# The part between two quantized feed-forwards: one layer norm for two, statistics tile by tile, convolution from PSUM, a logarithm series on GpSimd, another order

### What is the reference?

```python
x = x + 0.5 * ffn(_layernorm(x))              # fp4 feed-forward, eps 1e-5
x = x + attn(_layernorm(x))                   # the block between
x = x + 0.5 * ffn(_layernorm(x))

def attn(x):                                  # x is already one layer norm of the stream
    x = x + mamba2(layernorm(x, ln1_w, ln1_b), ...)
    x = x + mlp(layernorm(x, ln2_w, ln2_b), ...)

def mamba2(x):
    z, xBC, dt_raw = split(x @ in_proj_w.T)   # 512, 640, 8 columns
    dt = softplus(dt_raw + dt_bias)
    xBC = silu(sum(conv_w[:, k] * pad(xBC)[:, k:k + L] for k in range(4)) + conv_b)
    A = -exp(A_log); dA = exp(dt * A)
    ...                                       # scan over tokens, gate with silu(z), norm, out_proj
```

### What was edited?

The two norms are computed from one pair of statistics. With m and v the mean and variance of a tile's row, the first norm has mean 0 and variance v / (v + eps), so both together are (x - m) / sqrt(v (1 + eps) + eps^2) up to the order of the terms. Statistics are taken for each tile as soon as the feed-forward has written it. ScalarE writes m - x and scales it; the sign is taken back by -ln1_w. ln1 is applied in PSUM, and the high and low parts are made from there. The residual A (the first norm alone) is scaled after the first chunk's front. The three taps are added from the product's PSUM bank; the first three columns of the own half get their terms from a small sum made on GpSimd. The in_proj products go to three banks. The softplus series runs on GpSimd, with its start and one reciprocal on VectorE and its exponential on ScalarE. The order of the stages is another, and the last splits of the MLP's weights come after the first chunk's front.

```diff
-        def norm_stats_dve(dve, chain, source, tiles):
+        def norm_stats_dve(dve, h, source, tiles):
             for t in range(tiles.start, tiles.stop):
                 ins = dve.bn_stats(stats[:, t, :], source[:, t, :])
             ins.then_inc(ln_chain, 1)
-            dve.wait_ge(ln_chain, chain)
+            dve.wait_ge(ln_chain, TILES + h + 1)
             for t in range(tiles.start, tiles.stop):
                 ins = dve.bn_aggr(mv[:, t, :], stats[:, t, :])
             ins.then_inc(st_ready, 1)
-
-        def norm_apply_dve(dve, n, source, tiles, to):
-            dve.wait_ge(rs_ready, n + 1)
-            for t in range(tiles.start, tiles.stop):
-                ins = dve.tensor_scalar(to[:, t, :], source[:, t, :], mv[:, t, 0:1], rstd[:, t:t + 1], ALU.subtract, ALU.mult)
-            return ins
...
+        def exponent_act(act):
+            act.wait_ge(const_ready, 2)
+            act.activation(a_root[:, :], alog[:, :], ACT.Exp, scale=0.5).then_inc(const_ready, 1)
+            act.wait_ge(const_ready, 3)
+            act.activation(minus_root[:, :], a_root[:, :], ACT.Copy, scale=-1.0).then_inc(const_ready, 1)
+
+
+        def stats_dve(dve, t):
+            dve.wait_ge(res_ready, t + 1)
+            dve.bn_stats(stats[:, t, :], X[:, t, :]).then_inc(ln_chain, 1)
+            dve.wait_ge(ln_chain, t + 1)
+            dve.bn_aggr(mv[:, t, :], stats[:, t, :]).then_inc(st_ready, 1)
 
         def batch(b):
             g, a, e = BATCHES[b]
-            return g, X[:, g * GROUP:(g + 1) * GROUP, :], slice(a, e)
-
-        def first_norm_dve(dve, b):
-            g, x_group, tiles = batch(b)
-            if b == 0:
-
-                dve.wait_ge(w_turned_ready, 2 * J)
-                dve.memset(raw[:, :, 0:TAPS - 1], 0.0).then_inc(halo_ready, 1)
-            else:
-
-                dve.wait_ge(m_xn_ready, b)
-            dve.wait_ge(res_ready, g * GROUP + tiles.stop)
-            norm_stats_dve(dve, 3 * b + 1, x_group, tiles)
-
-        def second_norm_dve(dve, b):
-            g, x_group, tiles = batch(b)
-            norm_apply_dve(dve, 2 * b, x_group, tiles, A).then_inc(ln_chain, 1)
-            dve.wait_ge(ln_chain, 3 * b + 2)
-            norm_stats_dve(dve, 3 * b + 3, A, tiles)
-
-        def m_norm_dve(dve, b):
-            if b > 0:
-
-                dve.wait_ge(m_xt_ready, KD)
-            norm_apply_dve(dve, 2 * b + 1, A, batch(b)[2], m_xn).then_inc(m_xn_ready, 1)
+            return g, range(a, e), slice(g * GROUP + a, g * GROUP + e)
+
+        def root_pool(pool, b):
+
+            _, _, tiles = batch(b)
+            pool.wait_ge(st_ready, tiles.stop)
+            pool.tensor_scalar(ve[:, tiles], mv[:, tiles, 1], 1.0 + EPS, EPS * EPS, ALU.mult, ALU.add).then_inc(ve_done, 1)
+            pool.wait_ge(ve_done, b + 1)
+            pool.tensor_tensor(rstd[:, tiles], ve[:, tiles], neg_half[:, 0:1].to_broadcast([P, tiles.stop - tiles.start]),
+                               ALU.pow).then_inc(rs_ready, 1)
+
+        def once_root_pool(pool, b):
+            _, own, tiles = batch(b)
+            count = len(own)
+            pool.tensor_tensor(once_ve[:, own[0]:own[-1] + 1], mv[:, tiles, 1], eps[:, 0:1].to_broadcast([P, count]), ALU.add)\
+                .then_inc(once_ve_done, 1)
+            pool.wait_ge(once_ve_done, b)
+            pool.tensor_tensor(once_rstd[:, own[0]:own[-1] + 1], once_ve[:, own[0]:own[-1] + 1],
+                               neg_half[:, 0:1].to_broadcast([P, count]), ALU.pow).then_inc(once_rs_ready, 1)
+
+        def centred(t):
+
+            return m_xn[:, t, :] if t < GROUP else A[:, t - GROUP, :]
+
+        def normed(b, t):
+            return m_xn[:, t, :] if b == 0 else own_xn[:, t, :]
+
+        def centre_act(act, t):
+            if t == 0:
+
+                act.wait_ge(w_turned_ready, 2 * J)
+            act.wait_ge(st_ready, t + 1)
+            act.activation(centred(t), X[:, t, :], ACT.Identity, scale=-1.0, bias=mv[:, t, 0:1]).then_inc(m_centred_ready, 1)
+
+        def scale_act(act, b):
+            g, in_group, tiles = batch(b)
+            act.wait_ge(rs_ready, b + 1)
+            act.wait_ge(m_centred_ready, tiles.stop)
+            for t in in_group:
+                m = act.activation(normed(b, t), centred(g * GROUP + t), ACT.Copy, scale=rstd[:, g * GROUP + t:g * GROUP + t + 1])
+            m.then_inc(m_xn_ready, 1)
+
+        def once_act(act, b):
+
+            act.wait_ge(once_rs_ready, b)
+            for t in batch(b)[1]:
+                m = act.activation(A[:, t, :], A[:, t, :], ACT.Copy, scale=once_rstd[:, t:t + 1])
+            m.then_inc(a_ready, 1)
...
         def m_affine_act(act, b):
             if b == 0:
                 act.wait_ge(const_in, 16 * N_CONST)
-            else:
-
-                act.wait_ge(m_xlo_ready, b * KD)
+                act.activation(minus_ln1[:, :], ln1_wc[:, :], ACT.Copy, scale=-1.0).then_inc(minus_ready, 1)
+                act.wait_ge(minus_ready, 1)
             for kt in range(KD):
                 act.wait_ge(m_xt_ready, b * KD + kt + 1)
-                act.activation(m_xT[:, kt, columns(b)], m_turned(b)[kt][:, columns(b)], ACT.Identity,
-                               scale=ln1_wc[:, kt:kt + 1], bias=ln1_bc[:, kt:kt + 1]).then_inc(m_xa_ready, 1)
+                act.activation(m_turned(b)[kt][:, columns(b)], m_turned(b)[kt][:, columns(b)], ACT.Identity,
+                               scale=minus_ln1[:, kt:kt + 1], bias=ln1_bc[:, kt:kt + 1]).then_inc(m_xa_ready, 1)
 
         def m_split_act(act, b):
             for kt in range(KD):
                 act.wait_ge(m_xa_ready, b * KD + kt + 1)
-                act.activation(m_xT_hi[BATCHES[b][0]][:, kt, columns(b)], m_xT[:, kt, columns(b)], ACT.Copy)\
+                act.activation(m_xT_hi[BATCHES[b][0]][:, kt, columns(b)], m_turned(b)[kt][:, columns(b)], ACT.Copy)\
                    .then_inc(m_xhi_ready, 1)
 
         def m_split_dve(dve, b):
             g = BATCHES[b][0]
             for kt in range(KD):
                 dve.wait_ge(m_xhi_ready, b * KD + kt + 1)
-                dve.tensor_tensor(m_xT_lo[g][:, kt, columns(b)], m_xT[:, kt, columns(b)],
-                                   m_xT_hi[g][:, kt, columns(b)].bitcast(F32), ALU.subtract).then_inc(m_xlo_ready, 1)
+                dve.tensor_tensor(m_xT_lo[g][:, kt, columns(b)], m_turned(b)[kt][:, columns(b)],
+                                  m_xT_hi[g][:, kt, columns(b)].bitcast(F32), ALU.subtract).then_inc(m_xlo_ready, 1)
+
+        def used_bank(g, n):
+            return (ip[0], ip[1], ip[2], ip[0], ip[1])[n] if g == PREFIX else (seg[0], ip[0], ip[1], seg[0], ip[0])[n]
 
         def use_bank(pe, g, n):
-            before = g * CT + n - 1
-            if before > 0:
-                pe.wait_ge(ip_used, before)
+
+            convolved = ((0, 0, 0, 1, 2), (0, CT - 1, CT, CT + 1, CT + 2))[g][n]
+            if convolved > 0:
+                pe.wait_ge(conv_ready, convolved)
             return used_bank(g, n)
...
         def z_pe(pe, t):
-            pe.wait_ge(m_xlo_ready, KD * len(BATCHES))
-            if t == 2:
+            pe.wait_ge(m_xlo_ready, KD * (2 if t < GROUP - 1 else len(BATCHES)))
+            if t < 2:
+
+                pe.wait_ge(res_ready, TILES)
+                pe.wait_ge(hlo_ready, 2 * TILES)
+            elif t == 2:
                 pe.wait_ge(z_used, 1)
-            elif t == 3:
-                pe.wait_ge(ip_used, 2 * CT)
+            else:
+                pe.wait_ge(conv_ready, CT + 3)
...
         def channel_act(act, g, n):
             ct = ORDER[n]
             act.wait_ge(ip_ready, g * CT + n + 1)
-            act.wait_ge(halo_ready, g + 1)
             act.activation(xs[g][:, ct, :], used_bank(g, n), ACT.Identity, bias=cbias[:, ct:ct + 1],
-                           scale=taps[:, ct, TAPS - 1:TAPS])
-            act.activation(raw[:, ct, TAPS - 1:TAPS - 1 + GT], used_bank(g, n), ACT.Copy).then_inc(ip_used, 1)
-
-        def conv_dve(dve, g, n, between):
-            ct = ORDER[n]
+                           scale=taps[:, ct, TAPS - 1:TAPS]).then_inc(ip_used, 1)
+
+        def conv_dve(dve, g, n):
+            ct, bank = ORDER[n], used_bank(g, n)
             ch = Chain(dve, conv_chain, g * CT + n, TAPS - 2)
             dve.wait_ge(ip_used, g * CT + n + 1)
-            for k in range(TAPS - 1):
+            if g == PREFIX:
+                dve.tensor_scalar(halo[:, ct, :], bank[:, GT - (TAPS - 1):GT], carry[:, 0:1], None, ALU.mult)\
+                   .then_inc(halo_ready, 1)
+            else:
+                if n == 0:
+                    dve.wait_ge(halo_chain, 4)
+                dve.tensor_tensor(xs_own[:, ct, 0:TAPS - 1], xs_own[:, ct, 0:TAPS - 1], halo_sum[:, ct, :], ALU.add)\
+                   .then_inc(halo_added, 1)
+                dve.wait_ge(halo_added, n + 1)
+            for k in range(TAPS - 2, -1, -1):
+                back = TAPS - 1 - k
+                if back > 1:
+                    ch.last()
```

(194 more changed lines are left out.)

116 lines of the change are left out of this document (64 added, 52 removed).

### What did one profiled run look like?

How to read it: one execution, slowest core, us unless ns; L and a number is a source line. 1 busy time by engine, 2 the same in 40 slices (tenths; PEclk the granted TensorE clock), 3 DMA queues, 4 the chain that set the end, 5 groups by cost and what they waited for, 6 DMA issues and landing times.

```text
span 291.0 us, 3655 instructions; the slowest of 8 cores (288.1 to 291.0 us)
## 1 busy us (share of the span) xinstructions
PE 225.0 (77%) x1182; PEld 175.6 (60%) x1182; DVE 226.3 (78%) x483; ACT 142.6 (49%) x294; POOL 136.5 (47%) x155
## 2 busy tenths in 40 slices
PE   0038969699999568766796988999878996968785
PEld 0026647578888455642584544765667996656774
DVE  4789999988788988789979968689964476694581
ACT  2235656556655345677139562333453554633442
POOL 2475677568767515326352504565611053332540
PEclk9999998999999979997758897999989997998999
DMA  5997100000000000000000000000000000000001
GB/s 136 297 330 205 21 0 3 1 0 2 0 1 2 0 0 0 0 2 1 1 0 0 18 0 2 0 2 0 0 3 0 1 2 0 1 0 2 0 18 54
DMA packets 8050, 8.07 MB, mean 28 GB/s; under 512 B 2592, under 2 KB 7200, under 8 KB 8032
## 3 DMA queue, kind: packets, MB, share of 16 engines
q1 hardware_dynamic: 7216, 7.06, 8.5%
q10 hardware_dynamic: 816, 0.79, 0.9%
HBM read 7.19 MB, written 0.52 MB: 26 GB/s over the span
## 4 chain that ended last, share of the span: by engine, by line
DVE 43%; PE 23%; POOL 12%; issue 9%; ACT 9%; DMA 2%; SPq 0%; DVEq 0%; POOLq 0%; ACTq 0%
DVE xs_prefix L1146 4%; PE gu L295 4%; PE gu L297 4%; PE gu L296 4%; DVE xs_own L1146 4%; DMA X<-in_L_attn_x 2%; DVE h_room L639 2%; POOL hq L540 2%; DVE h_room L572 2%; POOL hq L543 2%; DVE stats L973 2%; POOL rstd L968 1%; PE hT_ps L302 1%; DVE w L398 1%; POOL m_xT L1316 1%
## 5 line engine op out<-in xcount | busy, mean ns | idle before, releaser
L295 PE MATMUL gu<-gu_hi,f_xT_hi 128*128 128x512 f32 (+1 forms) x72 | 30.8, 428 | 4.4 <-DVE h_room L639 2.6
L296 PE MATMUL gu<-gu_lo,f_xT_hi 128*128 128x512 f32 (+1 forms) x72 | 28.9, 402 | 0.0
L297 PE MATMUL gu<-gu_hi,f_xT_lo 128*128 128x512 f32 (+1 forms) x72 | 28.8, 400 | 0.0
L540 POOL TENSOR_TENSOR hq<-h_magic,h_room 128x704 f32<-128x704 bf16 (+1 forms) x12 | 18.0, 1497 | 22.2 <-DVE h_room L639 22.2
L526 POOL TENSOR_TENSOR xq<-x_magic,f_xn 128x256 f32<-128x256 bf16 x12 | 8.4, 704 | 23.8 <-DVE f_xn L631 23.8
L295 PE MATMUL xd<-dn_hi,hT_hi 128*128 128x256 f32 x60 | 18.6, 310 | 1.3 <-ACT hT_lo L714 0.7
L295 PEld LDWEIGHTS gu<-gu_hi,f_xT_hi 128*128 128x128 f32 x72 | 14.9, 206 | 7.5 <-DVE h_room L639 3.3
L302 PE MATMUL gu<-ident,wq 128*128 128x128 f32 x24 | 5.7, 385 | 16.9 <-POOL wq L413 15.5
L296 PE MATMUL xd<-dn_lo,hT_hi 128*128 128x256 f32 x60 | 17.2, 286 | 0.0
L1146 DVE SCALAR_TENSOR_TENSOR xs_own<-raw,taps,xs_own 128x512 f32<-128x512 f32 x15 | 15.4, 1041 | 2.1 <-ACT raw L1137 1.9
L297 PE MATMUL xd<-dn_hi,hT_lo 128*128 128x256 f32 x60 | 17.1, 285 | 0.0
(11 more groups left out here) (297 smaller groups left out, 800.2 us busy)
## 6 DMA issues: line engine op xcount, KB each, us to landing
in_raw<-in_L_attn_in_proj_w SPq DMA_DIRECT2D x1, 1160.0 KB, 15.1
fc_raw<-in_L_attn_fc_w SPq DMA_DIRECT2D x1, 1024.0 KB, 18.9
pj_raw<-in_L_attn_proj_w SPq DMA_DIRECT2D x1, 1024.0 KB, 20.6
X<-in_L_attn_x ACTq DMA_DIRECT2D x3, 256.0 KB, 14.8
w<-in_L_ffn_w_down SPq DMA_DIRECT2D x2, 352.0 KB, 9.0
out_raw<-in_L_attn_out_proj_w SPq DMA_DIRECT2D x1, 512.0 KB, 16.5
out_x<-X SPq DMA_DIRECT2D x4, 128.0 KB, 1.7
w<-in_L_ffn_w_gate SPq DMA_DIRECT2D x1, 384.0 KB, 4.0
```

The source lines that it names most:

```text
L295: pe.matmul(out, w_hi, m_hi, start=start, stop=False, skip_group_check=shared)
L296: pe.matmul(out, w_hi, m_lo, start=False, stop=False, skip_group_check=shared)
L297: return pe.matmul(out, w_lo, m_hi, start=False, stop=stop, skip_group_check=shared)
L540: pool.tensor_tensor(hq[:, odd, cols], h_magic[:, odd, cols], h[:, odd, cols], ALU.subtract)\
```

### How long did it take before?

| what | us |
| --- | --- |
| time, median of 3 runs | 294.71 (293.46 to 294.92) |
| the profiled execution's own time | 292.75 |
| span of the profiled core, the slowest of 8 | 291.0 (288.1 to 291.0) |
| PE busy | 225.0 (77%) |
| DVE busy | 226.3 (78%) |
| ACT busy | 142.6 (49%) |
| POOL busy | 136.5 (47%) |
| chain that ended last: DVE | 43% |
| chain that ended last: PE | 23% |
| chain that ended last: POOL | 12% |
| chain that ended last: issue, ACT, DMA | 9%, 9%, 2% |

### What happened to the run time?

About level: a run takes 0.46% less time than it did.

The changed kernel takes 292.51 us (median of 7 runs, 291.94 to 292.89) against 294.71 us for the kernel before; the ratio is 0.9954, with a 95% interval of 0.9932 to 0.9975. The two medians are 2.2 us apart (0.7%) and the ratio says 0.5%, where 11.5 us (3.9%) were forecast.

What follows compares the result with a forecast made beforehand. VectorE was taken to set the time between the feed-forwards; of 16.2 us taken off it 12.5 us were counted as gained, less 1 us for the late weight splits: 294.7 - 11.5, about 283 us, range 275 to 291 us.

Steps and rivals of the forecast that it cites:

- about 1 us: After the first front: the weight splits put off until then cost about 1 us later.
- TensorE can absorb 12 to 13 us before it is the bound: Between the feed-forwards: TensorE, idle about 7.5 us in each of two stretches, can take some 12 to 13 us more.
- 12.5 us: Between the feed-forwards: the part of VectorE's 16.2 us relief counted as gained, before 1 us for the splits.
- comes out about even: ScalarE loses raw copies, 4.8 us for eight of ten, and gains the centring and scaling, for no net change.
- three own-half batches: After the feed-forward's last tile: these batches still need that tile, then root, scaling, turning and splitting before TensorE's products.
- VectorE's relief: Between the feed-forwards: second norm's writing 5.2 us, its statistics 1.5 us and 36 softplus steps 9.5 us leave VectorE, together 16.2 us.
- no gain and little loss: The 30 tap steps stay on VectorE, 936 ns each in the prefix half; reading PSUM was expected to change little.
- The rival of the prediction: ScalarE's feed-forward work and GpSimd's series cost 18 us against 16.2 gained, giving 296 us; slower by over 0.5%: 0.08.

### Why was the prediction wrong?

It said 283 us, in a range of 275 to 291, and the kernel took 292.5. The direction was right and the size was not: 2.2 us instead of 11.5.

**The main cause: work placed ahead of the first chunk's norm gives the gain back.** The changed order puts the scaling of the residual (roots on GpSimd, four instructions on ScalarE) and the last four weight splits (high parts on ScalarE, low parts on GpSimd) behind the first front of the scan. With both moved into a gap some 15 us earlier, and nothing else changed, the kernel took 286.3 us instead of 292.5. The prediction counted "about 1 us" for the splits and nothing for the residual's scaling; together they cost 6.2 us (292.5 less 286.3). This term was mis-sized because it was taken without its place. ScalarE works its list in order: once the first chunk's output y was complete, it still waited 1.0 us for the residual's roots, then scaled the residual and made the high parts, 3.7 us together, and so began y's norm 4.7 us late, where it had begun at once in the kernel before. From the first state of the scan to the first chunk's output projection the kernel took 17.7 us instead of 13.1. The next chunk took 13.5 us instead of 9.6: on seven of eight cores TensorE, after it had stood idle for part of the time, ran 7 to 9 us of it at 1.2 GHz instead of 2.4, and on the eighth, where the clock was back in time, the chunk took 10.1 us. With the two moved, these stretches took 13.1 and 9.7 us, and in the next chunk the clock fell on no core. The lead of 8.3 us that this gave at the second chunk's projection was 5.7 us at the last addition: from the one to the other a core took 90.8 us at a mean clock of 0.94, and the same core of the changed kernel 87.6 us at 1.00. Why the clock falls less there after it has fallen more before stays open.

**The second step: "TensorE can absorb 12 to 13 us before it is the bound".** The two windows had 15 us of idle TensorE, and of it the prediction took 12.5 us as won without a wait priced in between. At the first state only 7.3 us had been won. VectorE was freed as forecast and TensorE had time, but ScalarE bound in between. The prediction said of it that it "comes out about even", and by busy time it does (142.6 to 146.9 us). By order it does not: the centring and scaling of the last tile, new on ScalarE, stood behind the exponential's table load and two products, and TensorE waited 4.8 us for them. Moving only the eighth tile's last feed-forward step, 6.5 us earlier, won nothing (293.0 us). Moving also the work on the own batches ahead of the exponential, in the kernel that took 286.3 us, gave 283.6 us and a first state 3.3 us earlier; TensorE began the last batch 3.1 us earlier, and on five of eight cores its clock was higher too (0.95 instead of 0.82 from 125 to 162 us), where it took 34.2 us instead of 36.5 from that start to the first state. That answers to the forecast of 283, but it took two other orders to get there. What is left between 7.3 + 3.3 and the forecast 12.5 us was not taken apart; what TensorE's clock costs in this stretch (0.82 on seven of eight cores of the changed kernel) was in no term of the prediction. The prediction also speaks of three own-half batches; there are two, three own tiles and the last one.

**VectorE's relief: right in kind, too small.** 16.2 us were counted, 26.0 us went. The largest term that was missed is the taps, VectorE's multiply-and-add steps of the convolution. The prediction expected "no gain and little loss" from reading PSUM; the thirty steps took 29.4 us from SBUF (14.0 and 15.4) and 22.4 us from PSUM (30 at a median of 748 ns). VectorE lost 26 us and the kernel 2.2, so most of what was taken off VectorE was not on the path, or came back as the waits above.

**The rival of the prediction** was that extra work of ScalarE in the first feed-forward and GpSimd's long series would cost 18 us. Neither showed: the fifth tile is done at 96.2 us against 95.8 us before (medians of cores), and with ten of seventeen series steps left out in each half the kernel took 293.1 us, no less than with them (292.5).

### What carries over to other kernels?

- When an engine is relieved, ask of every engine that the new code touches what stands ahead of the urgent instruction in its list and what that waits for. Of such a wait, only what outlasts the wait for the urgent input costs (here 1.0 of 5.22 us), but all the work behind it does (3.7 us); a gap some 15 us earlier took the same work without delay to what followed.
- Price an idle stretch of TensorE with the clock after it: here a wait of 4 us was followed by a next chunk that took 3.4 to 3.9 us more. And follow the clock to the end of the kernel, since the rest then ran at a higher one and took 87.6 us instead of 90.8.
- Two moves that hide behind one another have to be tried together: moving the weight splits alone won 2.4 us, moving the residual's scaling alone nothing, both together 6.2 us. The weight parts, left on GpSimd with the scaling gone from ahead of them, ran beside VectorE's last step of y, which took 5.57 us instead of 0.69.
